# Host-side partition-major layout of the expert weights that are cast from f32 to bf16

**Trace summary.** One profiled execution on the slowest core, in us unless ns is written; L12 is line 12 of the kernel. 1 busy time (PEld: TensorE's weight loads), 2 busy tenths in 40 slices (PEclk: granted clock), 3 DMA queues, 4 the chain that ended last, 5 costly groups with the idle time before them and its releaser, 6 DMA issues.

```text
span 1508.7 us, 33293 instructions; the slowest of 8 cores (1462.8 to 1508.7 us)
## 1 busy us (share of the span) xinstructions
PE 1315.0 (87%) x13320; PEld 798.2 (53%) x13320; DVE 497.0 (33%) x1065; ACT 541.2 (36%) x672; POOL 415.5 (28%) x469
## 2 busy tenths in 40 slices
PE   3999977999989888888787758999999969998996
PEld 1445422444434444444444436767777756766674
DVE  3730375882223443455534531111111111111110
ACT  1752433221123787787866611111111111111111
POOL 2340100336000121121201123444444434443441
PEclk9999989999989999998988869999999999999999
DMA  9999999999999999999999793662573694389356
GB/s 198 215 118 107 127 108 107 158 175 123 115 173 108 117 145 153 157 154 143 123 119 136 194 291 77 158 173 51 130 200 65 182 319 87 51 271 262 62 141 168
DMA packets 85478, 224.79 MB, mean 149 GB/s; under 512 B 21904, under 2 KB 22928, under 8 KB 81232
## 3 DMA queue, kind: packets, MB, share of 16 engines
q0 software_dynamic: 72768, 172.59, 72.3%
q1 hardware_dynamic: 12272, 43.78, 9.6%
q10 hardware_dynamic: 288, 6.29, 1.3%
HBM read 516.72 MB, written 105.64 MB: 413 GB/s over the span
## 4 chain that ended last, share of the span: by engine, by line
PE 75%; DMA 9%; issue 6%; DVE 5%; ACT 3%; another core or an unknown queue 0%; POOL 0%; DVEq 0%; POOLq 0%; ACTq 0%; SPq 0%
PE PSQ L809 16%; PE PO L830 15%; PE PSQ L476 7%; PE PSQ L628 6%; PE PO L650 6%; PE PO L680 4%; PE PSQ L585 4%; DMA N<-wb,N 3%; PE PSQ L564 3%; DMA accT<-wb,N 2%; PE PSQ L589 2%; PE PSQ L532 2%; PE PSQ L581 2%; PE PSQ L593 2%; ACT N L1413 2%
## 5 line engine op out<-in xcount | busy, mean ns | idle before, releaser
L1413 ACT ACTIVATE N<-PSQ 128x1024 bf16<-128x1024 f32 x272 | 267.4, 1023 | 79.1 <-PE PSQ L628 40.1
L1437 ACT ACTIVATE N<-PSQ 128x512 bf16<-128x512 f32 x156 | 92.6, 597 | 520.4 <-PE PSQ L809 463.4
L809 PE MATMUL PSQ<-A,N 128*128 128x128 bf16 x2688 | 159.0, 221 | 20.3 <-DMA N<-wb,N 13.6
L809 PEld LDWEIGHTS PSQ<-A,N 128*128 128x128 bf16 x2688 | 155.2, 99 | 27.6 <-issue 22.7
L830 PE MATMUL PO<-N 128*128 128x512 bf16 x672 | 149.9, 382 | 5.4 <-DMA N<-wb,N 5.4
L628 PE MATMUL PSQ<-N 64*128 64x256 bf16 (+1 forms) x1392 | 115.4, 262 | 34.1 <-issue 18.6
L650 PE MATMUL PO<-accT,N 128*128 128x66 bf16 x2176 | 122.3, 199 | 23.1 <-issue 20.7
L1310 DVE TENSOR_SCALAR N<-PO,N 128x512 f32<-128x512 f32 x78 | 55.0, 746 | 264.8 <-PE PO L830 245.6
L809 PE MATMUL PSQ<-A,accT 128*128 128x128 bf16 x2304 | 133.3, 219 | 4.4 <-issue 4.4
L809 PEld LDWEIGHTS PSQ<-A,accT 128*128 128x128 bf16 x2304 | 130.5, 98 | 10.0 <-issue 5.3
L830 PE MATMUL PO<-accT,N 128*128 128x512 bf16 x576 | 129.0, 382 | 4.6 <-DMA accT<-wb,N 4.6
(11 more groups left out here) (263 smaller groups left out, 1606.8 us busy)
## 6 DMA issues: line engine op xcount, KB each, us to landing
wb<-w POOLq DMA_DIRECT2D x16, 2048.0 KB, 76.6
wb<-w POOLq DMA_DIRECT2D x7, 4096.0 KB, 107.0
accT<-x SPq DMA_DIRECT2D x16, 512.0 KB, 10.6
out<-accT SPq DMA_DIRECT2D x16, 512.0 KB, 15.6
A<-out SPq DMA_DIRECT2D x11, 512.0 KB, 18.6
out<-A SPq DMA_DIRECT2D x11, 512.0 KB, 15.0
N<-wb ACTq DMA_DIRECT2D x1, 4096.0 KB, 15.7
accT<-wb SPq DMA_DIRECT2D x1, 4096.0 KB, 22.6
```

Of the source, the lines that this page charges most:

```text
L809: ins = pe.matmul(out=QB[n][:, m * 128:(m + 1) * 128], lhsT=W1R[s][:, u:u + 128], rhs=xT[i % 2][:, kc * 128:(kc + 1) * 128], start=(m == 0 ...
L1413: a.activation(out=PT[n % NP], in_=PSQ[:, (n % 2) * 1024:(n % 2) * 1024 + 1024], func=AF.Exp, scale=0.125).then_inc(sm["a_exp"], 1)
L1437: a.activation(out=hidT[i % 2][:, n * 512:(n + 1) * 512], in_=QB[n], func=AF.Silu).then_inc(sm["a_silu"], 1)
```

**Starting point.**

- median of 3 runs: 1503.41 us (1499.92 to 1521.17)
- profiled execution, its own time: 1510.22 us
- its span (slowest core, core 3): 1508.7 us
- spans of the 8 cores: 1462.8 to 1508.7 us
- TensorE busy / ScalarE / VectorE / GpSimd: 87% / 36% / 33% / 28%
- software DMA queue, share of 16 engines: 72.3%
- casts issued from / last weight transfer of w issued: 49.8 us / 726.7 us

**Task.**

```python
x = x + linear_attention(layernorm(x)) @ Wo        # phi(x) = elu(x) + 1, no mask
y = layernorm(x)
y = y + mla(rmsnorm(y, g1))                        # causal softmax attention, k and v from a latent
h = rmsnorm(y, g2)
logits = h @ gate_w                                # top 2 of 8, gates = softmax of the two
hid = silu(einsum('td,edh->teh', h, w1))           # w1 [8, 1024, 2048] f32
ye = einsum('teh,ehd->ted', hid, w2)               # w2 [8, 2048, 1024] f32
out = x + y + einsum('te,ted->td', combine, ye)
```

**Modification.** The host stores each expert's arrays so that one SBUF partition's rows are next to each other: `w1[e]` as 128 partitions x 8 k x 2 halves x 1024, `w2[e]` as 128 partitions x 8 x 2 x 1024 (for expert 0 the pair index is the parity of k, for the others the half that k lies in). The rows that one transfer reads are still 4 KB of f32 each (1024 elements), now 8 KB apart within the 64 KB of a partition; before, they were 1 MB apart in `w1`, 512 KB in `w2[1..7]`. The cast of a `w2[e]` is now two transfers, so `dCast<e>` counts to 64 in place of 48. What is written to `wb1`, `wb2` and `wodd` is the same as before.

```diff
-        ("w1", [NE, D, ED]), ("w2", [NE, ED, D]),
+        ("w1", [NE, 128, KD, 2, ED // 2]), ("w2", [NE, 128, KH // 2, 2, D]),
...
                 o = wb1[e * 256:(e + 1) * 256, :].rearrange("(p h) (k n) -> p h k n", h=2, n=ED // 2)
-                i = wd["w1"][e].rearrange("(k p) (h n) -> p h k n", p=128, h=2)
+                i = wd["w1"][e].rearrange("p k h n -> p h k n")
                 for half in range(2):
                     g.dma_start(out=o[:, half], in_=i[:, half]).then_inc(sm["dCast%d" % e], 16)
             else:
-                o = wb2[(e - 1) * 256:e * 256, :].rearrange("(p h) (k n) -> p (h k) n", h=2, n=D)
-                i = wd["w2"][e].rearrange("(k p) n -> p k n", p=128)
-                g.dma_start(out=o, in_=i).then_inc(sm["dCast%d" % e], 16)
+                o = wb2[(e - 1) * 256:e * 256, :].rearrange("(p h) (k n) -> p h k n", h=2, n=D)
+                i = wd["w2"][e].rearrange("p k h n -> p h k n")
+                for half in range(2):
+                    g.dma_start(out=o[:, half], in_=i[:, half]).then_inc(sm["dCast%d" % e], 16)
...
-        w2_first = wd["w2"][0].rearrange("(m o p) n -> p o m n", o=2, p=128)
+        w2_first = wd["w2"][0].rearrange("p m o n -> p o m n")
...
-                    g.wait_ge(sm["dCast%d" % e], 32 if e == 0 else 48)
+                    g.wait_ge(sm["dCast%d" % e], 32 if e == 0 else 64)
...
+    wmap["w1"] = np.ascontiguousarray(wmap["w1"].reshape(NE, KD, 128, 2, ED // 2).transpose(0, 2, 1, 3, 4))
+    w2 = wmap["w2"].reshape(NE, KH // 2, 2, 128, D).transpose(0, 3, 1, 2, 4)
+    late = wmap["w2"].reshape(NE, 2, KH // 2, 128, D).transpose(0, 3, 2, 1, 4)
+    wmap["w2"] = np.ascontiguousarray(np.concatenate([w2[:1], late[1:]], axis=0))
```

More of the change, by code:

```diff
@@ L1427, in scalar_program @@
         a.wait_ge(sm["t_av"], NSTEP)
-        a.wait_ge(sm["dCast7"], 48)
+        a.wait_ge(sm["dCast7"], 64)
         a.dma_start(out=W1R[1][:, 0:8192].rearrange("p (k n) -> p k n", n=ED // 2),
@@ L1732, in sync_program @@
         y.wait_ge(sm["t_av"], NSTEP)
-        y.wait_ge(sm["dCast7"], 48)
+        y.wait_ge(sm["dCast7"], 64)
         y.dma_start(out=W1R[1][:, 8192:16384].rearrange("p (k n) -> p k n", n=ED // 2),
```

**Forecast.** TensorE was taken to bound the kernel. Shorter gaps (23 us) and the fWuv wait (7 us) gave 30 us at most; about 40% of it, 12 us, was taken: 1503 - 12 = 1491 us, range 1464 to 1508 us.

**After the run.** The edit cost 1.5% of the run time.

The changed kernel is slower. Its median is 1547.92 us (1515.43 to 1640.26, 10 runs) against 1503.22 us of the kernel before (10 runs); the ratio is 1.015, 95% interval 1.0091 to 1.021. That ratio leaves out the runs of a kernel that lie more than 1.5% above its own fastest one, which were seven of the ten here, so it is lower than that of the medians, 1.030. On another chip the same kernel took 1523.06 us against 1481.09 us, ratio 1.0296 (1.0244 to 1.0349). The profiled execution took 1535.93 us, its span is 1534.3 us on core 3, and the cores span 1484.6 to 1534.3 us.

A forecast was written before the change was run, and what follows sets the result against it.

The forecast's parts named there:

- Casts are off the path by themselves.: Expert weight casts: last reads land some 50 us before the first expert block needs them; ending earlier gains nothing directly.
- Nearer rows make each 4 KB row quicker, by a fifth to a third.: Expert weight casts: nearer rows assumed a fifth to a third quicker, so the same casts fill less of the time.
- Loads that share the queue.: Weight loads in the attention stretch: only the load of fWuv was counted, a TensorE wait of 7 us to go.
- The sum: Attention stretch: 23 us of gaps plus 7 us of fWuv wait, 30 us at most; about 40% taken, 12 us.
- The gaps are instruction fetches behind cast packets, and quicker casts shorten them by 40% of 23 us.: Attention stretch: 23 unexplained TensorE gaps, 39.3 us, read as fetches queued behind casts; at most 23 us would go.
- The sign: Attention stretch: TensorE's gaps were to become shorter, at most 23 x 1.0 = 23 us less.
- The other side.: Casts: neighbouring rows share a memory part, each a fifth slower, last read some 60 us later; 1535 us, chance 0.06.

**Why the prediction was wrong.**

The main cause of the measured outcome: with the new layout the 16 DMA engines no longer finish their shares of a transfer together, so loads of attention weights (`aWo`, `fWq`) that queue behind the casts land late and TensorE waits for them, 14.6 and 16.3 us on core 3. Each engine posts when its share of a transfer is done. The last post of such a load came up to 59 us after the first for `aWo` and up to 94 us for `fWq`, where before it was 2 to 5 and 5 to 9 us. The median core began the causal attention 20 us later (502.8 in place of 482.7 us). A padding of 4 KB per partition, which leaves rows, transfers and their number alone, brought the posts of `aWo` back to 3 to 6 us apart, took both waits away and gave 1.007 times the time of the kernel before (1.0032 to 1.0106). The changed kernel stood at 1.015 (1.0091 to 1.021) and, on another chip, 1.030; on the chip of the padded one it was not run, but the new layout for `w1` alone gave 1.0175 there (1.0108 to 1.0243). A second loss, 17 us on the median core, lies in the causal attention (400.5 to 417.1 us). It goes with the layout of the casts issued in that stage; how the layout does it stays open.

- **"Casts are off the path by themselves."** Right: the last read of the expert arrays landed at 766.9 + 107.3 = 874 us, and the first expert matmul of that core ran at 918.5 us. No expert block waited for a cast.
- **"Nearer rows make each 4 KB row quicker, by a fifth to a third."** This step failed; it was assumed from a low rate at a full share. The casts' packets took 303 ns on average before and 291 ns after (110 to 275 us, median of the eight cores), 4% less, and the rate stayed (111 GB/s before, 112 after, on core 3). The padded kernel, whose rows are as near and whose engines are even, moved 114 GB/s in that stretch, the old layout with each `w2` cast split in two 113 GB/s on the same chip. So nearness brought next to nothing, and the unevenness came on top: some engines ran ahead and then stood idle, others fell behind, and what waits for a transfer waits for the slowest engine.
- **Loads that share the queue.** The sum had only one of them, `fWuv`, with a gain of 7 us. That wait did vanish from core 3, but because TensorE came 18 us later (445.2 in place of 427.2 us), when `fWuv` had landed (436.8 us). `aWo` and `fWq`, which had landed with 18 and about 13 us to spare, were put at nothing without a look at these margins. On core 3 they took 113 and 102 us to land in place of 79 and 72 us, and TensorE waited 14.6 and 16.3 us. With one cast each moved behind these loads the waits were gone and the attention began at 474 us on the median core (changed kernel: 503 us, and 494 us on another chip), but the attention itself then took 424.3 us, and at 1.0155 (1.008 to 1.023) the time had not clearly fallen.
- **The gaps are instruction fetches behind cast packets, and quicker casts shorten them by 40% of 23 us.** Meant are the times in the causal attention in which TensorE stands and no engine explains it. That they are fetches fits the traces: on cores 3 and 5, before and after, each of the 15 to 19 gaps above 1 us in the attention ended 0.8 to 1.6 us after a 16 KB packet of the instruction queue. That it is cast packets that hold a fetch up was not shown. The sign was wrong. Fewer, longer gaps came out, 58.3 us in place of 44.7 us on the median core, the longest 8.6 in place of 4.7 us. The gaps explain 14 of the 17 us; the granted clock beside them fell from 0.92 to 0.89 (medians of the first 350 us of attention), between the levels of 1.2 and 2.4 GHz. With the old layout for just the casts issued in the attention, it took 390.7 us in place of 408.9 us on the same chip and the kernel 1505.8 in place of 1523.1 us. A fetch that lands behind a lagging engine would lengthen the gaps, but the spread of the posts after 500 us does not put the kernels in the order of their attention: 14 us with 400.5 us (kernel before), 25 us with 390.7 us (old layout in the attention), 43 us with 401.5 us (new layout for `w1` alone), 32 us with 417.1 us (changed kernel).
- **The other side.** It was named as rows that fall on the same part of the memory, each a fifth slower, with 1535 us at a chance of 0.06. That the time came out near it is luck: no row-wide slowdown showed in the rate, and no last read was late for the experts.

What part of the memory the engines contend for, if any, no run shows. The Trainium skill, "DMA: Bandwidth & Descriptors", section "Specifications", gives 8 partitions per engine by convention. An estimate from it, if the 8 lie next to each other, is that each engine now starts 8 x 64 = 512 KB from the next one, where it was 8 x 8 = 64 KB in `w1`. The Trainium skill, "DMA: Bandwidth & Descriptors", section "Latency and other measured facts", reports copies that slow at large power-of-two row pitches (512 KiB to 8 MiB per partition) and, at 4 MiB, recover when the pitch is padded by 4 KiB, with channel aliasing as an unverified inference. By that rule padding should help, and it did here for the posts, at the 64 KB between partitions of this kernel; its drop in rate did not appear, only the unevenness. Splitting each `w2` cast in two, the rest old, cost nothing (ratio 0.996). Still open: why the padded layout has a longer attention, 406.6 us, than the old layout with the same split, 393.0 us on the same chip. Each of these figures comes from one profiled execution, and the changed kernel gave 417.1 and 408.9 us on two chips, so a few us between kernels mean nothing.

**What to carry to other kernels.**

A layout that looks better for one transfer can unbalance the DMA engines: judge it by how far apart the 16 completions of a transfer lie, not by bytes per second. A share that fell at an unchanged rate went with it here, but is no proof alone, since shorter packets lower the share too. When background transfers change, list the loads that queue behind them and the margin of each; the ones that land just in time are the price. If the parts that the engines read side by side lie a large power of two apart, try a small padding; here 4 KB on 64 KB was enough for the loads, though the old layout, with other power-of-two distances, was even as well.

**What the runs showed of the hardware that was not expected.**

- Half of the engines led and half lagged: 8 posts of `aWo` on core 3 at 150 to 166 us and 8 at 190 to 208 us, where all 16 had come within 5 us. Six of the eight cores show the same two groups of eight.
- New layout for one of the two arrays was enough: 1.0175 (1.0108 to 1.0243), with `aWo` posting over 55 to 62 us on seven of eight cores.
- Across the seven different kernels profiled, the length of the attention roughly followed its gaps: 390.7 us with 39.7 us of gaps, 393.0 with 39.6, 400.5 with 44.7, 401.5 with 49.4, 406.6 with 48.1, 417.1 with 58.3 and 424.3 with 67.2 us (medians of 8 cores).
